# Cross-attention scores: the order and the widths of VectorE's maxima over the four score banks

## The chip, the cores and the metric

The kernel runs on one core of a Trainium2 chip. The metric is the device time of one execution in microseconds (us). Three timed runs of the kernel before gave 1125.4, 1126.61 and 1127.18 us, median 1126.61. One further execution was profiled.

## The reference, cut to what matters

The program is one decoder layer on 2 x 512 tokens of 512 channels: a self-attention with squared scores, a quantised cross-attention, a feed-forward part with one shared and eight routed experts. The change is in the cross-attention, whose keys are the 2 x 1024 context rows taken together (2048 keys), for 1024 queries and 16 heads of width 32:

```python
q = _fq_sym(q, axis=-1)
k = _fq_sym(k, axis=-1)
v = _fq_sym(v, axis=2)
attn = jnp.einsum('bhqd,bhkd->bhqk', q, k)
attn = jax.nn.softmax(attn.astype(jnp.float32), axis=-1)
attn = _fq_unsigned(attn, axis=-1)
out = jnp.einsum('bhqk,bhkd->bhqd', attn, v)
```

For each query and head the kernel needs the maximum over 2048 scores before it can take the exponential. The largest softmax value becomes exactly 255 in the unsigned quantisation, so the exponential is written straight to 8 bits, with a bias of -step x maximum + ln 255.

## The kernel before, in words

Self-attention comes first, then keys, values and queries of the cross-attention (`keys_values_queries`), then its scores (`cross_scores`), then the output projection and the experts. The change touches `cross_scores` alone.

**Units.** The work is cut into 128 units n = 16 t + h, of query tile t (0 to 7, 128 queries) and head h (0 to 15). Each engine has its own `step(t, h, n)`, and `units` (line 1259) runs it for every unit: tile 0 is written out, from unit 15 on a hardware loop covers 16 units in each of its 7 turns (unit 15 of a tile, then units 0 to 14 of the next), and the end is written out again. In the loop the values that waits compare with are held in registers. GpSimd's program is written out for all units. All queues run in order, and semaphores alone tie them together.

**Score banks.** The 2048 scores of a unit lie in four PSUM banks of 512: three in `s_a[u]`, which is there twice (u = h % 2), and one in `s_b`, which is there once. One more bank, `turned`, serves in turn for the value product of one unit and the transposed probabilities of another.

**TensorE** (`step`, line 1485), for unit n: wait until ScalarE has read `s_a` of unit n-1 (`ea_ok`); the three matmuls of `scores_a` for unit n+1 (line 1454); `values` of unit n-3, 16 small matmuls into `turned` (line 1472), after ScalarE's copy of unit n-2 has left `turned` and GpSimd has unpacked unit n-3 (`moved`, `pT_ok`); wait until ScalarE has read `s_b` of unit n (`eb_ok`), then `scores_b` for unit n+1 (line 1460); wait until VectorE has evicted the values (`out_read`, line 1499), then 8 transposes of the probabilities of unit n-1 into `turned` (line 1478).

**VectorE** (`step`, line 1420), for unit n: maximum of bank 0 of `s_a` (line 1424, 512 columns, wait `sa_ok` 2n+1); maximum of banks 1 and 2 (line 1426, 1024 columns, wait `sa_ok` 2n+2); eviction of the values of unit n-4 from `turned` (line 1431, wait `av_ok`); maximum of `s_b` (line 1439, wait `sb_ok`); maximum of the three maxima (line 1441); the bias (line 1445), which releases ScalarE (`bias_ok`). Every wait stands in front of all that follows it on this queue.

**ScalarE** (`step`, line 1393), for unit n: exponential of `s_b` with its sum (line 1406, waits `pairs_ok` for unit n-2, then `bias_ok`), exponential of `s_a` with its sum (line 1408), copy of the transposed probabilities of unit n-1 out of `turned` (line 1414, waits for the transposes).

**GpSimd** unpacks each copied unit with two casts (line 1322). In the first tile it quantises the values of one head per unit as well (lines 1307 to 1312). In later tiles it scales the outputs of the tile before. SyncE's queue issues only loads of weights in this stage.

`sa_ok` rises twice per unit: after bank 0 and after bank 2. The lines of TensorE behind this:

```python
if c != 1:
    ins.then_inc(sa_ok, 1)
```

Of the kernel before, what the change touches and what calls it, by code (L numbers as in the profile page):

```python
# [13 lines left out]
ALU = mybir.AluOpType  # L14
ACT = mybir.ActivationFunctionType
AX_X = mybir.AxisListType.X
# [672 lines left out]
def at_least(n, first):  # L689
    return not isinstance(n, int) or n >= first  # L690
# [510 lines left out]
FRONT = 3 * 512  # L1201
# [5 lines left out]
def cross_scores(nc, k_parts, v_raw, v_rstep, v_int, q_int, q_step, q_nstep, o_raw, z_sum, wp_dram, bp_dram, wp, ident16,  # L1207
# [3 lines left out]
    with ExitStack() as ctx:  # L1211
        def sb(name, shape, dt):
            return ctx.enter_context(nc.sbuf_tensor(name, shape, dt))

        def psum(name, shape, dt):
            return ctx.enter_context(nc.psum_tensor(name, shape, dt))

        def sem(name):
            return ctx.enter_context(nc.semaphore("cs_" + name))

        top = sb("cs_top", [P, 2, 3], F32)
# [6 lines left out]
        s_a = [psum(f"cs_s_a{i}", [P, FRONT], F32) for i in range(2)]  # L1228
# [3 lines left out]
        sa_ok = sem("sa_ok")  # L1232
# [9 lines left out]
        max_ok = sem("max_ok")  # L1242
# [16 lines left out]
        def units(engine, step):  # L1259
            for h in range(H - 1):  # L1260
                step(0, h, h)
            with engine.Fori(0, TT - 1) as t:
                step(t, H - 1, t * H + H - 1)
                for h in range(H - 1):
                    step(t + 1, h, t * H + H + h)
            step(TT - 1, H - 1, UNITS - 1)
            for n in range(UNITS, UNITS + LAG + 1):
                step(TT, n - UNITS, n)

        def exists(n):  # L1270
            return not isinstance(n, int) or 0 <= n < UNITS
# [4 lines left out]
        @block.sync  # L1276
        def _(sp):
            sp.wait_ge(v_done, H)
            sp.dma_start(w_raw, wp_dram.rearrange("(k p) n -> p k n", p=P)).then_inc(w_in, 16)
            sp.dma_start(bias_p[:, :], bp_dram.partition_broadcast(P)).then_inc(w_in, 16)  # L1280
            sp.wait_ge(wlo_ok, CK)
            for c in range(RAW):
                sp.dma_start(ff_raw[:, c, :], ff_dram[c, :, :]).then_inc(ff_in[c], 16)
# [134 lines left out]
        @block.vector  # L1418
        def _(v_):
            def step(t, h, n):  # L1420
                u = h % 2
                if exists(n):
                    v_.wait_ge(sa_ok, 2 * n + 1)
                    nc.vector.tensor_reduce(top[:, u, 0:1], s_a[u][:, 0:512], AX_X, ALU.max).then_inc(max_ok, 1)  # L1424
                    v_.wait_ge(sa_ok, 2 * n + 2)
                    nc.vector.tensor_reduce(top[:, u, 1:2], s_a[u][:, 512:FRONT], AX_X, ALU.max).then_inc(max_ok, 1)  # L1426
                if at_least(n, LAG + 1) and exists(n - LAG - 1):
                    head = (h - LAG - 1) % H
                    tile = t if h > LAG else t - 1
                    v_.wait_ge(av_ok, n - LAG)  # L1430
                    nc.vector.tensor_scalar(o_raw[:, tile, head * D:(head + 1) * D], turned[:, 0:D], 1.0, None,  # L1431
                                            ALU.mult).then_inc(out_read, 1)
                if exists(n):
                    if h == 0:
                        v_.wait_ge(low_heads, 3 * t + 2)
                    if h == HH:
                        v_.wait_ge(high_heads, 3 * t + 2)
                    v_.wait_ge(sb_ok, n + 1)
                    nc.vector.tensor_reduce(top[:, u, 2:3], s_b[:, :], AX_X, ALU.max).then_inc(max_ok, 1)  # L1439
                    v_.wait_ge(max_ok, 3 * n + 3)  # L1440
                    nc.vector.tensor_reduce(top1[:, u:u + 1], top[:, u, :], AX_X, ALU.max).then_inc(top_ok, 1)
                    v_.wait_ge(top_ok, n + 1)
                    if at_least(n, 2):
                        v_.wait_ge(ea_ok, n - 1)
                    nc.vector.tensor_scalar(bias[:, u:u + 1], top1[:, u:u + 1], nstep_now[:, h:h + 1], LN_PMAX,  # L1445
                                            ALU.mult, ALU.add).then_inc(bias_ok, 1)

            units(v_, step)

        @block.tensor  # L1450
        def _(pe):
            def scores_a(t, h, u):
                for c in range(FRONT // 512):
                    ins = nc.tensor.matmul(s_a[u][:, c * 512:(c + 1) * 512], q_int[0:3 * D, t, h, :],  # L1454
                                           k_parts[0:3 * D, h, c * 512:(c + 1) * 512], start=True, stop=True)
                    if c != 1:
                        ins.then_inc(sa_ok, 1)

            def scores_b(t, h):
                nc.tensor.matmul(s_b[:, :], q_int[0:3 * D, t, h, :], k_parts[0:3 * D, h, FRONT:KEYS], start=True,  # L1460
                                 stop=True).then_inc(sb_ok, 1)

            def values(t, h, n):
                head = (h - LAG) % H
                pe.wait_ge(moved, n - 1 if exists(n - 2) else UNITS)
                if not exists(n - 1):
                    pe.wait_ge(out_read, n - LAG)
                pe.wait_ge(pT_ok, 2 * (n - LAG) + 2)
                if isinstance(t, int) and (t == 0 or t == 1 and h < LAG) or head >= H - LAG:
                    pe.wait_ge(v_done, head + 1)  # L1470
                for k in range(KT):
                    ins = nc.tensor.matmul(turned[:, 0:D], pT[:, (h - LAG) % 2, k, :],  # L1472
                                           v_int[:, k, head * D:(head + 1) * D], start=(k == 0), stop=(k == KT - 1))
                ins.then_inc(av_ok, 1)

            def transposes(u):
                for k in range(PAIR_TILES):
                    ins = nc.tensor.transpose(turned[:, k * (P // 2):(k + 1) * (P // 2)].bitcast(F16),  # L1478
                                              p_int[:, u, 2 * k * P:2 * (k + 1) * P].bitcast(F16), ident16[:, :])
                ins.then_inc(pairs_ok, 1)  # L1480

            def step(t, h, n):
                u = h % 2
                following = exists(n + 1)
                next_t, next_h = t + (h + 1) // H, (h + 1) % H
                if at_least(n, 1) and exists(n - 1):
                    pe.wait_ge(ea_ok, n)
                if following:
                    scores_a(next_t, next_h, 1 - u)
                if at_least(n, LAG) and exists(n - LAG):  # L1490
                    values(t, h, n)
                if following:
                    pe.wait_ge(eb_ok, n + 1)
                    scores_b(next_t, next_h)
                if at_least(n, 1) and exists(n - 1):
                    if at_least(n, 2):
                        pe.wait_ge(moved, n - 1)
                    if at_least(n, LAG):
                        pe.wait_ge(out_read, n - LAG + 1)
                    transposes(1 - u)  # L1500

            scores_a(0, 0, 0)
            scores_b(0, 0)
            units(pe, step)
# [956 lines left out]
```

## Time and profile before

| what | value |
|---|---|
| median of three timed runs | 1126.61 us (1125.4 to 1127.18) |
| the profiled execution, its time | 1133.16 us |
| its span, first to last instruction | 1131.4 us |
| mean granted TensorE clock | 0.945 |
| busy: PE, DVE, ACT, POOL | 942.5, 756.8, 641.9, 588.3 us |
| `cross_scores`, first matmul to last eviction | 360.56 to 792.91 us |
| maxima over 512, 1024 and 512 columns, each x128 | 88.5, 155.7, 87.4 us busy |

PE is TensorE's matmuls, PEld its weight loads, DVE VectorE, ACT ScalarE, POOL GpSimd. Times in rows are us from the start of the span. In a row of the timeline the first number is the start, the second the length, and the bracket at the end tells how long the engine had been idle and what released it. A clock of 1.00 is 2.4 GHz, 0.50 is 1.2 GHz. A row of the windows gives the stretch, then each engine's busy us with its number of instructions in brackets.

### The profile page before, as it was taken

The page shows a single profiled execution, that of the slowest core. Times are in us where ns is not written, and L with a number is a line of the kernel's source. Part 1 is how long each engine was busy: PE and PEld are TensorE (multiplying, and loading weights), DVE is VectorE, ACT ScalarE, POOL GpSimd, SP SyncE. Part 2 cuts the span into 40 slices and gives each one's busy share as a digit, 9 for nine tenths or more (in the row PEclk, how much of TensorE's full clock was granted, in tenths as well). Part 3 has the DMA queues.
Part 4 walks back from the last instruction along what each step waited for, and adds up shares of the span by engine and source line. Part 5 has one row for each costly group of instructions (what it writes and reads, how often), then busy time and mean ns, then how long its engine had stood idle before and what let it go on. Part 6 is the DMA issues. An engine that isn't in the chain of part 4 may idle for free. (4 is left out here: it accounts for less than half of the span.)

```text
span 1131.4 us, 19983 instructions
## 1 busy us (share of the span) xinstructions
PE 942.5 (83%) x6993; PEld 613.2 (54%) x6993; DVE 756.8 (67%) x1375; ACT 641.9 (57%) x1024; POOL 588.3 (52%) x637
## 2 busy tenths in 40 slices
PE   4988988899986777677777777776999899999996
PEld 3753754688774334333333333333778655656565
DVE  6757747799989768899999999996535411111217
ACT  2445254376577867999999999997233012121221
POOL 1226026456632898888888878787756200000014
PEclk9989999999997656999999999998899899999999
DMA  8500001311000001001000000000022891232116
GB/s 309 202 1 2 1 1 39 112 38 37 10 1 1 1 1 48 1 0 69 15 0 0 0 0 0 0 0 1 2 80 102 327 371 60 80 107 75 56 58 203
DMA packets 24859, 68.18 MB, mean 60 GB/s; under 512 B 2722, under 2 KB 6818, under 8 KB 23778
## 3 DMA queue, kind: packets, MB, share of 16 engines
q1 hardware_dynamic: 20114, 52.48, 12.6%
q0 software_dynamic: 4400, 14.42, 4.0%
q8 instruction: 35, 0.57, 0.2%
q10 hardware_dynamic: 288, 0.52, 0.2%
q14 instruction: 22, 0.18, 0.0%
HBM read 49.07 MB, written 18.35 MB: 60 GB/s over the span
## 5 line engine op out<-in xcount | busy, mean ns | idle before, releaser
L1322 POOL CAST cs_pT<-cs_pairs 128x1024 f16<-128x1024 uint8 x256 | 258.7, 1038 | 67.0 <-ACT cs_pairs L1414 66.2
L1408 ACT ACTIVATE cs_p_int<-cs_s_a,cs_bias,cs_step_now 128x1536 uint8<-128x1536 f32 x128 | 208.9, 1632 | 0.0
L1426 DVE TENSOR_REDUCE cs_top<-cs_s_a 128x1 f32<-128x1024 f32 x128 | 155.7, 1216 | 2.7 <-PE cs_s_a L1454 2.7
L1478 PE MATMUL cs_turned<-ident,cs_p_int 128*128 128x128 f16 x1024 | 85.1, 231 | 72.9 <-DVE stage L1431 72.7
L1454 PE MATMUL cs_s_a<-k_parts,q_int 96*128 96x512 bf16 x384 | 117.3, 419 | 14.9 <-ACT cs_p_int L1408 11.5
L1478 PEld LDWEIGHTS cs_turned<-ident,cs_p_int 128*128 128x128 f16 x1024 | 65.0, 103 | 109.8 <-issue 104.5
L2307 PE MATMUL ff_h<-ff_experts,ff_zgT 128*128 x368 | 112.9, 460 | 0.9 <-ACT ff_zgT L1846 0.9
L1424 DVE TENSOR_REDUCE cs_top<-cs_s_a 128x1 f32<-128x512 f32 x128 | 88.5, 692 | 28.9 <-PE cs_s_a L1454 24.9
L1472 PEld LDWEIGHTS cs_turned<-v_int,cs_pT 128*128 128x128 f16 x2048 | 61.8, 97 | 80.7 <-issue 74.7
L1406 ACT ACTIVATE cs_p_int<-cs_s_b,cs_bias,cs_step_now 128x512 uint8<-128x512 f32 x128 | 100.7, 787 | 3.1 <-DVE cs_bias L1445 3.1
L1414 ACT COPY cs_pairs<-cs_turned 128x512 int32<-128x512 int32 x128 | 75.1, 587 | 43.8 <-PE cs_turned L1478 40.5
L1960 POOL DMA_DIRECT2D ff_zg<-slots x23 | 12.5, 542 | 167.8 <-PE ff_pc L2295 161.2
L1472 PE MATMUL cs_turned<-v_int,cs_pT 128*128 128x32 f16 x2048 | 72.4, 178 | 23.5 <-issue 14.3
L1439 DVE TENSOR_REDUCE cs_top<-cs_s_b 128x1 f32<-128x512 f32 x128 | 87.4, 683 | 2.2 <-PE cs_s_b L1460 1.9
L2307 PEld LDWEIGHTS ff_h<-ff_experts,ff_zgT 128*128 128x128 f32 x368 | 68.1, 190 | 35.5 <-issue 1.4
L2153 DVE TENSOR_TENSOR ff_run_g<-ff_run_s,ff_h 128x352 f32<-128x352 f32 x23 | 12.0, 521 | 94.0 <-ACT ff_run_s L1900 83.8
L251 POOL TENSOR_TENSOR stage<-stage,mask 128x512 f32<-128x512 f32 x32 | 40.3, 1276 | 60.8 <-ACT stage L322 60.8
L1460 PE MATMUL cs_s_b<-k_parts,q_int 96*128 96x512 bf16 x128 | 53.8, 420 | 13.9 <-ACT cs_p_int L1406 2.5
L2330 PE MATMUL ff_py<-ff_experts,ff_gT 128*128 x138 | 63.2, 593 | 0.8 <-DVE ff_gT L2111 0.8
L1900 ACT ACTIVATE ff_run_s<-ff_h 128x352 f32<-128x352 f32 x23 | 10.7, 465 | 88.5 <-PE ff_h L2307 88.5
L1454 PEld LDWEIGHTS cs_s_a<-k_parts,q_int 96*128 (+1 forms) x384 | 30.3, 104 | 49.9 <-issue 29.6
L2110 DVE COPY ff_gT<-ff_pc 128x256 f32<-128x256 f32 x23 | 9.8, 425 | 61.1 <-PE ff_pc L2318 61.1
(318 smaller groups left out, 2183.6 us busy)
## 6 DMA issues: line engine op xcount, KB each, us to landing
ff_experts<-in_experts_dram SPq DMA_DIRECT2D x8, 2176.0 KB, 12.0
slots<-sa_zero SPq DMA_DIRECT2D x1, 5888.0 KB, 24.8
ff_zg<-slots POOLq DMA_DIRECT2D x23, 256.0 KB, 2.9
run_y<-ff_yv SPq DMA_DIRECT2D x23, 256.0 KB, 2.0
ff_raw<-in_weights_dram SPq DMA_DIRECT2D x6, 768.0 KB, 5.2
ck_raw<-in_ctxT_dram SPq DMA_DIRECT2D x8, 512.0 KB, 3.4
stage<-in_cwkv_dram SPq DMA_DIRECT2D x2, 1024.0 KB, 5.0
out_dram<-x_res SPq DMA_DIRECT2D x8, 256.0 KB, 2.1
```

The lines of the kernel that those rows point to most:

```text
L1322: nc.gpsimd.tensor_copy(tiles[:, r, :, :], keys[:, r, :, :]).then_inc(pT_ok, 1)
L1406: nc.scalar.activation(p_int[:, u, FRONT:KEYS], s_b[:, :], ACT.Exp, bias=bias[:, u:u + 1], scale=step_now[:, h:h + 1], accum_out=z_now[:, ...
L1408: nc.scalar.activation(p_int[:, u, 0:FRONT], s_a[u][:, :], ACT.Exp, bias=bias[:, u:u + 1], scale=step_now[:, h:h + 1], accum_out=z_now[:, ...
L1414: nc.scalar.copy(pairs[:, 1 - u, :], turned[:, :].bitcast(I32)).then_inc(moved, 1)
L1424: nc.vector.tensor_reduce(top[:, u, 0:1], s_a[u][:, 0:512], AX_X, ALU.max).then_inc(max_ok, 1)
L1426: nc.vector.tensor_reduce(top[:, u, 1:2], s_a[u][:, 512:FRONT], AX_X, ALU.max).then_inc(max_ok, 1)
L1439: nc.vector.tensor_reduce(top[:, u, 2:3], s_b[:, :], AX_X, ALU.max).then_inc(max_ok, 1)
L1454: ins = nc.tensor.matmul(s_a[u][:, c * 512:(c + 1) * 512], q_int[0:3 * D, t, h, :], k_parts[0:3 * D, h, c * 512:(c + 1) * 512], start=True ...
L1472: ins = nc.tensor.matmul(turned[:, 0:D], pT[:, (h - LAG) % 2, k, :], v_int[:, k, head * D:(head + 1) * D], start=(k == 0), stop=(k == KT - 1))
L1478: ins = nc.tensor.transpose(turned[:, k * (P // 2):(k + 1) * (P // 2)].bitcast(F16), p_int[:, u, 2 * k * P:2 * (k + 1) * P].bitcast(F16), ...
L2307: ins = nc.tensor.matmul(out[u % 2][:, 0:I_W], zgT[:, u % 2, k, :], w, start=(k == 0), stop=(k == CK - 1))
L2330: ins = nc.tensor.matmul(py[u % 2][:, :], gT[0:rows, u % 2, j, :], w, start=(j == 0), stop=(j == DN - 1))
```

## The change

VectorE's first maximum now takes banks 0 and 1 together (1024 columns), then the values are evicted, and the maximum of bank 2 alone (512 columns) follows the eviction. TensorE's first signal of a unit moves from bank 0 to bank 1. The number of instructions on each engine and the number of signals per unit stay as they were.

```diff
                 if exists(n):
                     v_.wait_ge(sa_ok, 2 * n + 1)
-                    nc.vector.tensor_reduce(top[:, u, 0:1], s_a[u][:, 0:512], AX_X, ALU.max).then_inc(max_ok, 1)
-                    v_.wait_ge(sa_ok, 2 * n + 2)
-                    nc.vector.tensor_reduce(top[:, u, 1:2], s_a[u][:, 512:FRONT], AX_X, ALU.max).then_inc(max_ok, 1)
+                    nc.vector.tensor_reduce(top[:, u, 0:1], s_a[u][:, 0:1024], AX_X, ALU.max).then_inc(max_ok, 1)
                 if at_least(n, LAG + 1) and exists(n - LAG - 1):
                     ...
                     nc.vector.tensor_scalar(o_raw[:, tile, head * D:(head + 1) * D], turned[:, 0:D], 1.0, None,
                                             ALU.mult).then_inc(out_read, 1)
                 if exists(n):
+                    v_.wait_ge(sa_ok, 2 * n + 2)
+                    nc.vector.tensor_reduce(top[:, u, 1:2], s_a[u][:, 1024:FRONT], AX_X, ALU.max).then_inc(max_ok, 1)
                     if h == 0:
...
                 for c in range(FRONT // 512):
                     ins = nc.tensor.matmul(...)
-                    if c != 1:
+                    if c >= 1:
                         ins.then_inc(sa_ok, 1)
```

## Rows read from the trace of the kernel before

**Rows 1.** Windows: length; busy PE, PEld, DVE, ACT, POOL; clock, DMA share, GB/s.

```profile
380.00:426.00 46.00, 32.33 (x282) 16.81 (x283) 31.68 (x61) 29.95 (x51) 44.30 (x54) 0.52 0.01 1
...
430.00:441.00 11.00, 9.07 (x83) 5.01 (x82) 8.82 (x19) 8.93 (x15) 6.90 (x11) 0.50 0.10 39
441.00:784.00 343.00, 246.81 (x3029) 134.50 (x3027) 312.17 (x650) 321.69 (x541) 284.68 (x323) 1.00 0.02 7
```

**Rows 2.** Timeline of two units in tile 2, all engines, in order of time.

```profile
502.08 0.82 PE L1454 MATMUL cs_s_a<-k_parts,q_int 96*128 96x512 bf16 x3 [0.21 <-ACT cs_p_int L1408]
...
502.50 0.69 DVE L1424 TENSOR_REDUCE cs_top<-cs_s_a 128x1 f32<-128x512 f32 x1 [0.35 <-PE cs_s_a L1454]
...
502.73 0.56 PE L1472 MATMUL cs_turned<-v_int,cs_pT 128*128 128x32 f16 x16
503.11 1.22 DVE L1426 TENSOR_REDUCE cs_top<-cs_s_a 128x1 f32<-128x1024 f32 x1
...
503.40 0.39 PE L1460 MATMUL cs_s_b<-k_parts,q_int 96*128 96x512 bf16 x1
504.24 0.18 DVE L1431 TENSOR_SCALAR stage<-cs_turned 128x32 f32 x1
...
504.57 0.61 PE L1478 MATMUL cs_turned<-ident,cs_p_int 128*128 128x128 f16 x8 [0.78 <-DVE stage L1431]
...
505.10 0.82 PE L1454 MATMUL cs_s_a<-k_parts,q_int 96*128 96x512 bf16 x3
505.25 0.21 DVE L1445 TENSOR_SCALAR cs_bias<-cs_top,cs_nstep_now 128x1 f32<-128x1 f32 x1
505.29 0.59 ACT L1414 COPY cs_pairs<-cs_turned 128x512 int32<-128x512 int32 x1 [0.33 <-PE cs_turned L1478]
...
505.77 0.79 ACT L1406 ACTIVATE cs_p_int<-cs_s_b,cs_bias,cs_step_now 128x512 uint8<-128x512 f32 x1
...
506.54 1.63 ACT L1408 ACTIVATE cs_p_int<-cs_s_a,cs_bias,cs_step_now 128x1536 uint8<-128x1536 f32 x1
...
508.31 0.59 ACT L1414 COPY cs_pairs<-cs_turned 128x512 int32<-128x512 int32 x1
...
508.40 0.82 PE L1454 MATMUL cs_s_a<-k_parts,q_int 96*128 96x512 bf16 x3 [0.21 <-ACT cs_p_int L1408]
508.79 0.79 ACT L1406 ACTIVATE cs_p_int<-cs_s_b,cs_bias,cs_step_now 128x512 uint8<-128x512 f32 x1
```

**Rows 3.** Timeline of tile 0, where ScalarE waits for a bias.

```profile
365.18 1.62 ACT L1408 ACTIVATE cs_p_int<-cs_s_a,cs_bias,cs_step_now 128x1536 uint8<-128x1536 f32 x1
...
366.89 0.21 DVE L1445 TENSOR_SCALAR cs_bias<-cs_top,cs_nstep_now 128x1 f32<-128x1 f32 x1
...
366.95 1.46 PE L1454 MATMUL cs_s_a<-k_parts,q_int 96*128 96x512 bf16 x3 [1.01 <-ACT cs_p_int L1408]
367.14 0.78 ACT L1406 ACTIVATE cs_p_int<-cs_s_b,cs_bias,cs_step_now 128x512 uint8<-128x512 f32 x1 [0.25 <-DVE cs_bias L1445]
```

**Rows 4.** Timeline of the seam between two turns of the loop, VectorE.

```profile
578.40 0.69 DVE L1424 TENSOR_REDUCE cs_top<-cs_s_a 128x1 f32<-128x512 f32 x1 [0.32 <-PE cs_s_a L1454]
...
581.24 0.21 DVE L1445 TENSOR_SCALAR cs_bias<-cs_top,cs_nstep_now 128x1 f32<-128x1 f32 x1
```

**Rows 5.** Timeline of the stretch at half clock behind tile 0.

```profile
433.70 1.49 PE L1454 MATMUL cs_s_a<-k_parts,q_int 96*128 96x512 bf16 x3
...
434.37 0.69 DVE L1424 TENSOR_REDUCE cs_top<-cs_s_a 128x1 f32<-128x512 f32 x1 [0.58 <-PE cs_s_a L1454]
...
435.22 1.23 DVE L1426 TENSOR_REDUCE cs_top<-cs_s_a 128x1 f32<-128x1024 f32 x1 [0.16 <-PE cs_s_a L1454]
...
437.50 1.49 PE L1454 MATMUL cs_s_a<-k_parts,q_int 96*128 96x512 bf16 x3
```

**Rows 6.** Timeline of one unit of tile 0: eviction, and the exponential behind it.

```profile
396.13 0.19 DVE L1431 TENSOR_SCALAR stage<-cs_turned 128x32 f32<-128x32 f32 x1 [0.71 <-PE cs_turned L1472]
...
398.00 0.79 ACT L1406 ACTIVATE cs_p_int<-cs_s_b,cs_bias,cs_step_now 128x512 uint8<-128x512 f32 x1
```

## The prediction, made before the changed kernel was run

> **What bounds the kernel now.** I read the windows first. In tile 0 (380 to 426 us) GpSimd is busy for 44.30 of 46 us: it sets the pace there. Just behind tile 0 (430 to 441 us) no engine is full and the clock is 0.50. From 441 to 784 us the clock is 1.00, ScalarE is busy for 321.69 of 343 us, VectorE for 312.17, GpSimd for 284.68 [rows 1]. ScalarE at 94% looks like the bound, but its own work allows a shorter unit than is seen, so I went on to the timeline.
>
> A unit of ScalarE that waits for nothing lasts 0.77 (first exponential to second, 505.77 to 506.54) + 1.77 (to the copy, 508.31) + 0.48 (to the next first exponential, 508.79) = 3.02 us [rows 2]. Two units take 6.32 us (scores of unit n+1 start at 502.08, those of unit n+3 at 508.40). So 0.28 us per pair of units is not ScalarE's. What is it? Follow one unit from its scores. Start 502.08; first maximum 502.50 (+0.42, bank 0 is there); second maximum 503.11 (+0.61); eviction 504.24 (+1.13); transposes 504.57 (+0.33); copy 505.29 (+0.72); first exponential 505.77 (+0.48); second 506.54 (+0.77); scores into the bank that it frees 508.40 (+1.86). The sum is 6.32 us, all of the pair's time, without a gap [rows 2]. The other parity comes out the same: scores 505.10, and 505.10 + 0.42 + 0.61 + 1.13 + 0.33 + 0.72 + 0.48 = 508.79, where its exponential starts. **The loop is a chain of latencies through the eviction**, and the two parities run such chains side by side. The bias is not on it: it starts at 505.25 and ScalarE takes it up at 505.77, 0.52 us later [rows 2].
>
> The stretch behind tile 0, at 1.2 GHz, is a shorter ring: scores 433.70, second maximum 435.22 (it waits for bank 2, idle 0.16), eviction, transposes, next scores 437.50, 3.80 us for one unit [rows 5].
>
> **The change, part by part.**
>
> *The eviction comes earlier.* It stands behind one maximum of 1024 columns instead of 512 and 1024. That takes 0.61 us off its way. The first maximum has to wait for bank 1 as well. No row waits for bank 1 at full clock; three score matmuls take 0.82 us and one takes 0.39, so a bank follows the last by (0.82 - 0.39)/2 = 0.215 us [rows 2]. Bounds: 0, and 0.43 (two banks). I take 0.215, since half clock shows banks evenly spaced: the third is ready 435.22 - 434.37 = 0.85 us behind the first [rows 5], 0.425 per bank, twice 0.2125. The eviction is then 0.42 + 0.215 + 1.13 = 1.765 us behind the scores instead of 2.16. The values must be in `turned` by then: their matmuls start at 502.73 and last 0.56, so they are done at 503.29, and the eviction would come at 503.85 [rows 2], 0.56 us of cover. The ring through the eviction falls to 6.32 - 0.395 = 5.925 us.
>
> The Trainium skill, page "TensorE: Matmul & The Clock Gate", section "Back-to-back issue gap", gives 216 ns for an isolated 512-column matmul and about 131 ns in a sustained stream. By the second figure bank 1 would be ready 0.085 us sooner and the estimate would fall by another 4.5 us; this trace's spacing agrees with the first.
>
> *The bias comes later.* The same instructions run on VectorE, in another order, so its work per unit is unchanged: from the first maximum to the bias 505.25 - 502.50 = 2.75 us [rows 2], with the third maximum (0.61) now between eviction and `s_b`. But all of it starts 0.215 us later. The bias starts 0.42 + 0.215 + 2.75 = 3.385 us behind the scores, and nothing behind it hides this any more. How soon does ScalarE follow? In the loop the trace never shows it waiting for the bias; the bound from above is 0.52 us [rows 2]. In tile 0 it does wait: bias 366.89, exponential 367.14, 0.25 us [rows 3]. I take 0.25: it is the same pair of instructions and a true wait. Below it there is no row; the bias itself lasts 0.21, which is the lower end. The new ring is 3.385 + 0.25 + 0.77 + 1.86 = 6.265 us. It is longer than the ring through the eviction (5.925) and than twice ScalarE's floor (6.04), so **it decides**. The pair goes from 6.32 to 6.265, 0.055 us less. The last units at half clock, counted below, end near 445 us, so there are (784 - 445)/6.32 = 53.6 pairs: **-2.9 us**.
>
> *Seams of the loop.* In the first unit of a turn the bias is 581.24 - 578.40 = 2.84 us behind the first maximum, not 2.75 [rows 4]. Before, the 0.52 us covered that. Now it is on the ring: 0.09 x 7 turns = **+0.6 us** (bounds 0 and, if both parities pay, 1.3).
>
> *Half clock behind tile 0.* The ring of 3.80 us needed bank 2; it now needs bank 1, 0.425 us sooner: 3.375. The bias ring, with banks at 0.425, is 0.67 + 0.425 + 2.75 + 0.25 + 0.77 + 1.86 = 6.725 for two, 3.36 for one. So some 0.40 us for each of three full units between 430 and 445: **-1.2 us** (bounds -0.4 and -1.7) [rows 5].
>
> *Tile 0.* GpSimd is 96% busy, so it costs nothing as long as VectorE and ScalarE stay within GpSimd's step of 4.6 us [rows 1]. Here the eviction waits for late values (idle 0.71), so the third maximum comes on top of the way to the exponential: eviction to bias 504.24 to 505.25 = 1.01 [rows 2], + 0.61 + 0.25 = 1.87; measured now 396.13 to 398.00 = 1.87 [rows 6]. It just fits; and were it 0.1 later, GpSimd's queue would cover it. The very first unit, at half clock, starts its long maximum 0.425 later and saves 0.61 - 0.425 of wait for bank 2: its bias is 0.19 us later, and the whole tile with it: **+0.2 us**.
>
> *Nothing else moves.* No DMA is issued or moved, on any queue. VectorE's queue has, behind the new wait for bank 2, only the maxima that need it; bank 2 is ready at 502.50 + 0.43 = 502.93, long before 503.85. GpSimd has 58 us to spare in the 343 [rows 1]. The tail of the stage follows the last exponential.
>
> **Sum:** -2.9 + 0.6 - 1.2 + 0.2 = -3.3 us. Against the profiled execution: span 1131.4 to 1128.1, its time 1133.16 to 1129.9. That execution lay 0.6% above the median of the runs shown (1126.61). I subtract from the median: 1123.3 us, -0.29%. I count 0.2% (2.3 us) as what a measurement of this kernel can tell from no change.
>
> **Rivals.**
>
> *A dearer release in the loop (no difference).* Waits in the loop compare with registers. TensorE's release by ScalarE shows it: 365.18 to 366.95 = 1.77 us in tile 0, 506.54 to 508.40 = 1.86 in the loop [rows 2, 3], 0.09 more. If the release by the bias pays 0.09 too, the pair is 6.355: +0.035 x 53.6 = +1.9, and the total +1.9 + 0.6 - 1.2 + 0.2 = +1.5 us, 1128.1. Against it: VectorE's release by bank 0 is 0.42 in the loop, with a register as well, and I see no sign that this one is dearer. The forecast falls to no gain at a release of 0.25 + 3.3/53.6 = 0.31 us.
>
> *The bias becomes the bound at a high price (slower).* Same place, release between the two ends, say 0.43 us, because the exponential, which needs the bias as an operand, has two waits in the loop. Then the pair is 6.445, +0.125 x 53.6 = +6.7, in all +6.3 us, 1132.9. It is slower by more than 0.2% from a release of 0.36 us. For it: the loop never shows less. Against it: the loop never had reason to.
>
> *The clock falls (slower).* TensorE now idles at other places: less ahead of the transposes (0.78 us, idle now [rows 2]), more ahead of the scores. If a third of the 343 us ran at 1.2 GHz with units of 3.375 instead of 3.13, that is 343/3 x 0.078 = +8.9 us, in all +5.6, 1132.2. Against it: clock 1.00 over the 343 us with TensorE busy for 72% of it [rows 1], and busy time per unit is unchanged.
> The Trainium skill, same page, section "A second HAM failure mode: psum-queue depth-cycling", says that small idle gaps between groups of 512-column matmuls that cycle through PSUM banks make the clock go back and forth. By that rule this loop would do so already; the trace does not agree, it holds 1.00.
>
> *The change does not do what it says (no difference).* If the values of unit n-4 were late by over 0.56 us, the eviction would wait for them and the third maximum behind it. The eviction's ring has another 0.34 us to spare, so the time would move only from 0.9 us on: near 1126.
>
> **How the numbers follow.** Forecast 0.62, dearer release 0.19, high price 0.08, clock 0.03, late values 0.03, and 0.05 for a large gain (bank 1 visible at once: -0.215 x 53.6 = -11.5 us on top, 1111.8; no row speaks for it). The forecast's own range goes from the lower release (0.21: -2.1 us) to a release of 0.29 (+2.1), 1121.2 to 1125.4, and a median of three moves by 1 us. The range reaches from 1120.3 to 1128.6: it takes in the dearer release and late values, and leaves out the two slower rivals and the large gain. Faster by over 0.2%: 0.62 + 0.05, less 0.05 for the forecast's part above 1124.4, 0.62. Within 0.2%: that 0.05 + 0.19 + 0.03, 0.27. Slower: 0.08 + 0.03, 0.11.
>
> **What would show it.** In the profile after: first maximum 0.635 us behind the scores and 1216 ns long; eviction 1.77 behind; transposes at 2.10; copy without idle time before it; the bias 3.385 behind, and then a row of the exponential with idle time released by the bias, 0.25 us behind its start. Pairs of 6.265 us, gaps between 3.02 and 3.25. Units of 3.4 us at 430 to 441. The prediction is wrong if the bias-to-exponential time is 0.31 us or more, if the second maximum's wait shows, or if the clock leaves 1.00 in the loop.

## The result, and the profile after

The changed kernel took 1125.51 us in the median of 20 runs (1123.49 to 1128.26). The kernel before, run beside it, took 1129.13 us (20 runs, 1125.4 to 1135.81). The ratio is 0.9968, 95% interval [0.9955, 0.9981]: 0.32% faster, 3.6 us. Predicted were -0.29% and -3.3 us. The profiled execution has a span of 1121.7 us, 9.7 less than before. Most of that difference is not the change's. The windows of the kernel before, then of the changed one, cut at the borders of the stage (length, then busy PE, PEld, DVE, ACT, POOL, then clock, DMA share, GB/s):

```profile
0.00:360.50 360.50, 311.33 (x2144) 226.75 (x2144) 279.23 (x388) 184.68 (x254) 137.50 (x125) 0.97 0.17 59
360.50:792.90 432.40, 310.01 (x3584) 167.59 (x3584) 373.35 (x768) 382.39 (x642) 360.60 (x418) 0.90 0.03 9
792.90:1131.40 338.50, 321.21 (x1265) 218.89 (x1265) 104.24 (x220) 74.83 (x128) 90.16 (x94) 0.97 0.36 127
```

```profile
0.00:357.90 357.90, 308.75 (x2144) 226.37 (x2144) 279.17 (x388) 184.46 (x254) 137.37 (x125) 0.98 0.17 59
357.90:786.80 428.90, 302.85 (x3584) 173.01 (x3584) 368.06 (x768) 383.98 (x642) 360.04 (x418) 0.90 0.02 9
786.80:1121.70 334.90, 320.38 (x1265) 217.80 (x1265) 103.96 (x219) 74.53 (x128) 90.38 (x94) 0.98 0.36 128
```

The stage itself went from 432.4 to 428.9 us, 3.5 us less. The stages around it, in which nothing was changed, differ by 2.6 and 3.6 us. That is the scatter of single executions, and why only the rows of the stage are read in what follows.

Two units of tile 2, to be laid beside [rows 2]:

```profile
503.50 0.82 PE L1454 MATMUL cs_s_a<-k_parts,q_int 96*128 96x512 bf16 x3 [0.68 <-ACT cs_p_int L1408]
...
504.14 1.22 DVE L1424 TENSOR_REDUCE cs_top<-cs_s_a 128x1 f32<-128x1024 f32 x1 [0.43 <-PE cs_s_a L1454]
504.16 0.56 PE L1472 MATMUL cs_turned<-v_int,cs_pT 128*128 128x32 f16 x16
...
505.28 0.18 DVE L1429 TENSOR_SCALAR stage<-cs_turned 128x32 f32 x1
505.38 0.68 DVE L1433 TENSOR_REDUCE cs_top<-cs_s_a 128x1 f32<-128x512 f32 x1
...
505.61 0.61 PE L1478 MATMUL cs_turned<-ident,cs_p_int 128*128 128x128 f16 x8 [0.56 <-DVE stage L1429]
505.98 0.68 DVE L1439 TENSOR_REDUCE cs_top<-cs_s_b 128x1 f32<-128x512 f32 x1
...
506.33 0.58 ACT L1414 COPY cs_pairs<-cs_turned 128x512 int32<-128x512 int32 x1
...
506.89 0.21 DVE L1445 TENSOR_SCALAR cs_bias<-cs_top,cs_nstep_now 128x1 f32<-128x1 f32 x1
...
507.13 0.78 ACT L1406 ACTIVATE cs_p_int<-cs_s_b,cs_bias,cs_step_now 128x512 uint8<-128x512 f32 x1 [0.22 <-DVE cs_bias L1445]
...
507.90 1.62 ACT L1408 ACTIVATE cs_p_int<-cs_s_a,cs_bias,cs_step_now 128x1536 uint8<-128x1536 f32 x1
...
509.51 0.58 ACT L1414 COPY cs_pairs<-cs_turned 128x512 int32<-128x512 int32 x1
...
509.75 0.82 PE L1454 MATMUL cs_s_a<-k_parts,q_int 96*128 96x512 bf16 x3 [0.67 <-ACT cs_p_int L1408]
```

Read it as a ring: scores 503.50, first maximum +0.64, bias +2.75, first exponential +0.24, second +0.77, scores again +1.85, together 6.25 us. It closes without a gap, and it runs through the bias. The bracket of the exponential, "0.22 <-DVE cs_bias", is the wait that the loop never showed before. The eviction is 1.78 us behind the scores, the transposes 2.11, and the copy at 506.33 has no idle time before it: this branch now has slack, 0.80 us pass from the copy to the exponential where 0.48 would do [rows 2].

The waits of the loop say the same. First the kernel before, from 441 to 784 us, then the changed one, from 441 to 778 us (total us, times, longest):

```profile
PE cs_turned L1478 <- DVE stage L1431: 68.9, 108, 0.9
...
ACT cs_pairs L1414 <- PE cs_turned L1478: 18.3, 56, 0.8
...
PE cs_s_a L1454 <- ACT cs_p_int L1408: 10.4, 53, 0.3
```

```profile
PE cs_s_a L1454 <- ACT cs_p_int L1408: 40.1, 82, 0.8
...
PE cs_turned L1478 <- DVE stage L1429: 27.0, 56, 0.6
...
ACT cs_p_int L1406 <- DVE cs_bias L1445: 12.0, 50, 0.4
ACT cs_pairs L1414 <- PE cs_turned L1478: 2.4, 6, 0.5
```

ScalarE's wait for the transposes is gone (18.3 to 2.4 us), and a wait for the bias has come (none to 12.0 us). TensorE's idle time has moved from the transposes (68.9 to 27.0 us) to the scores (10.4 to 40.1 us).

Where the 3.5 us of the stage came from, from its first scores to the start of the first exponential of units 16, 20 and 127 (behind unit 127 both kernels take 8.8 us to the end of the stage):

| from unit to unit | before | after | difference | predicted |
|---|---|---|---|---|
| first scores to 16 (tile 0, GpSimd's pace) | 360.56 to 430.71 | 357.95 to 428.57 | +0.5 | +0.2 |
| 16 to 20 (half clock before) | 430.71 to 445.49 | 428.57 to 441.09 | -2.3 | -1.2 |
| 20 to 127 (the loop) | 445.49 to 784.09 | 441.09 to 777.98 | -1.7 | -2.9 + 0.6 |

The last two are off in opposite directions, and the clock is in both. Behind tile 0 the changed kernel had full clock from its unit 18 on (windows of the changed kernel):

```profile
427.00:441.00 14.00, 10.84 (x122) 6.33 (x123) 12.96 (x28) 12.46 (x21) 10.96 (x15) 0.87 0.13 46
441.00:778.00 337.00, 240.24 (x2996) 140.00 (x2994) 306.46 (x643) 319.45 (x537) 280.57 (x320) 0.97 0.02 7
```

The clock was 0.87 there, against 0.50 in the stretch before the change [rows 1]. But the loop is at 0.97 instead of 1.00. The timeline shows where: behind the seams of tiles 3, 5 and 7 two units or so ran at 1.2 GHz, here the first of them.

```profile
528.69 0.82 PE L1454 MATMUL cs_s_a<-k_parts,q_int 96*128 96x512 bf16 x3 [0.83 <-ACT cs_p_int L1408]
...
531.61 1.48 PE L1454 MATMUL cs_s_a<-k_parts,q_int 96*128 96x512 bf16 x3
...
532.70 1.22 DVE L1424 TENSOR_REDUCE cs_top<-cs_s_a 128x1 f32<-128x1024 f32 x1 [0.41 <-PE cs_s_a L1454]
...
538.41 0.82 PE L1454 MATMUL cs_s_a<-k_parts,q_int 96*128 96x512 bf16 x3 [0.23 <-ACT cs_p_int L1408]
```

Three score matmuls take 1.48 us instead of 0.82, and the first maximum starts 1.09 us behind them instead of 0.64.

### The profile page after: what moved, and what is told of

It reads as the page before. It is cut to its first block and busy times, and to the rows that moved or that the text cites. A ratio compares the mean times of both kernels' runs of the same rounds, so it can differ in the third digit from the quotient of the medians.

```text
span 1121.7 us, 19983 instructions
## 1 busy us (share of the span) xinstructions
PE 932.0 (83%) x6993; PEld 617.2 (55%) x6993; DVE 751.2 (67%) x1375; ACT 643.0 (57%) x1024; POOL 587.8 (52%) x637
## 3 DMA queue, kind: packets, MB, share of 16 engines
q1 hardware_dynamic: 20114, 52.48, 12.5%
## 5 line engine op out<-in xcount | busy, mean ns | idle before, releaser
L1472 PEld LDWEIGHTS cs_turned<-v_int,cs_pT 128*128 128x128 f16 x2048 | 67.2, 97 | 64.3 <-issue 48.0
L2307 PEld LDWEIGHTS ff_h<-ff_experts,ff_zgT 128*128 128x128 f32 x368 | 68.9, 192 | 36.3 <-issue 2.9
```

The lines of the kernel that those rows point to most:

```text
L2307: ins = nc.tensor.matmul(out[u % 2][:, 0:I_W], zgT[:, u % 2, k, :], w, start=(k == 0), stop=(k == CK - 1))
```

## The experiments

The theory to be tested: two rings run side by side, one through the eviction, transposes and copy, one through the bias; the longer decides; the change shortened the first by 0.4 us and lengthened the second by 0.215, and now the second decides. The rivals: the eviction or ScalarE still decides; VectorE's work decides; the gain is the clock's.

All ratios are to the kernel before, run on the same chip in the same job, with 95% intervals.

**One maximum per bank.** VectorE starts with bank 0 again, but evicts behind bank 1.

```diff
-                    v_.wait_ge(sa_ok, 2 * n + 1)
-                    nc.vector.tensor_reduce(top[:, u, 0:1], s_a[u][:, 0:1024], AX_X, ALU.max).then_inc(max_ok, 1)
+                    v_.wait_ge(sa_ok, 3 * n + 1)
+                    nc.vector.tensor_reduce(top[:, u, 0:1], s_a[u][:, 0:512], AX_X, ALU.max).then_inc(max_ok, 1)
+                    v_.wait_ge(sa_ok, 3 * n + 2)
+                    nc.vector.tensor_reduce(top[:, u, 1:2], s_a[u][:, 512:1024], AX_X, ALU.max).then_inc(max_ok, 1)
...
-                    if c >= 1:
-                        ins.then_inc(sa_ok, 1)
+                    ins.then_inc(sa_ok, 1)
```

> The changed kernel, but banks 0 and 1 get a maximum each (512 columns), so VectorE starts when bank 0 is there: order bank 0, bank 1, eviction, bank 2, last bank, maximum of four. Theory (the ring through the bias decides: scores, first maximum, bias, exponentials, scores again, 6.26 us per pair in the changed kernel): the first maximum starts 0.42 us behind the scores instead of 0.64, one more start costs 0.09 us (two of 512 take 0.61 + 0.61 where one of 1024 takes 1.13), so the bias is 0.12 us earlier, the pair 6.14 us, still above ScalarE's floor of 6.04 or less: 0.12 x 53 = some 6 us below the changed kernel, ratio to the kernel before about 0.991. Rival (the eviction or ScalarE decides now): no difference to the changed kernel, 0.997. Rival (VectorE's work decides): 0.09 us more per unit, 128 x 0.09 = 11 us above the changed kernel, 1.007.

Measured: 1116.84 us, ratio 0.9898 [0.9874, 0.9922]. Timeline, one pair in tile 2:

```profile
503.00 0.82 PE L1456 MATMUL cs_s_a<-k_parts,q_int 96*128 96x512 bf16 x3 [0.57 <-ACT cs_p_int L1408]
...
503.43 0.69 DVE L1424 TENSOR_REDUCE cs_top<-cs_s_a 128x1 f32<-128x512 f32 x1
504.03 0.68 DVE L1426 TENSOR_REDUCE cs_top<-cs_s_a 128x1 f32<-128x512 f32 x1
...
504.63 0.18 DVE L1431 TENSOR_SCALAR stage<-cs_turned 128x32 f32 x1
...
506.23 0.21 DVE L1447 TENSOR_SCALAR cs_bias<-cs_top,cs_nstep_now 128x1 f32<-128x1 f32 x1
...
506.48 0.78 ACT L1406 ACTIVATE cs_p_int<-cs_s_b,cs_bias,cs_step_now 128x512 uint8<-128x512 f32 x1 [0.18 <-DVE cs_bias L1447]
...
509.10 0.82 PE L1456 MATMUL cs_s_a<-k_parts,q_int 96*128 96x512 bf16 x3 [0.57 <-ACT cs_p_int L1408]
```

The bias is 3.23 us behind the scores instead of 3.39, and the pair lasts 6.10 us instead of 6.25. One instruction more on VectorE made the kernel faster: VectorE's work is not the bound, and the rival of 1.007 falls. ScalarE's work is not the bound either, as the pair got shorter with the same work on ScalarE. This run does not separate the two rings, for the eviction too comes earlier, 1.63 us behind the scores instead of 1.78. The kernel that evicts behind bank 0, below, does.

**The first maximum waits for bank 2.** The cost of the later start is doubled.

```diff
-                    v_.wait_ge(sa_ok, 2 * n + 1)
+                    v_.wait_ge(sa_ok, 2 * n + 2)
```

> The changed kernel, but its first maximum (banks 0 and 1) waits for the signal of bank 2: the cost of the later start is doubled, 0.43 us behind bank 0 instead of 0.215. Theory (the bias ring decides): each pair 0.215 us longer, 6.475 us, in the loop 0.215 x 53 = 11 us above the changed kernel, ratio to the kernel before about 1.007; copies still without idle time before them in one of two units. Rival (the eviction's ring decides, or ScalarE): the eviction is at 1.98 us behind the scores, still earlier than in the kernel before (2.16), so at most the changed kernel's time plus nothing, 0.997.

Measured: 1159.0 us, ratio 1.0272 [1.0238, 1.0306]. Slower as the theory said, but by 2.7% where 0.7% was expected. Two units at full clock fit: scores 495.70 to 502.17, 6.47 us. But the next scores, and the windows, show what came on top:

```profile
495.70 0.82 PE L1454 MATMUL cs_s_a<-k_parts,q_int 96*128 96x512 bf16 x3 [0.68 <-ACT cs_p_int L1408]
...
502.17 0.82 PE L1454 MATMUL cs_s_a<-k_parts,q_int 96*128 96x512 bf16 x3 [0.68 <-ACT cs_p_int L1408]
...
505.29 1.49 PE L1454 MATMUL cs_s_a<-k_parts,q_int 96*128 96x512 bf16 x3
```

```profile
480.00:760.00 280.00, 203.69 (x2299) 116.69 (x2296) 235.07 (x493) 244.40 (x411) 217.86 (x249) 0.85 0.02 9
```

The clock is 0.85. Every third unit or so has its scores at 1.2 GHz, 1.49 us for three matmuls. That the clock is what came on top was tested by itself below.

**Only the widths.** The eviction goes back behind both maxima.

```diff
                     nc.vector.tensor_reduce(top[:, u, 0:1], s_a[u][:, 0:1024], AX_X, ALU.max).then_inc(max_ok, 1)
+                    v_.wait_ge(sa_ok, 2 * n + 2)
+                    nc.vector.tensor_reduce(top[:, u, 1:2], s_a[u][:, 1024:FRONT], AX_X, ALU.max).then_inc(max_ok, 1)
...
-                    v_.wait_ge(sa_ok, 2 * n + 2)
-                    nc.vector.tensor_reduce(top[:, u, 1:2], s_a[u][:, 1024:FRONT], AX_X, ALU.max).then_inc(max_ok, 1)
```

> Only the widths of the change (first maximum over banks 0 and 1, second over bank 2), the eviction back behind both maxima. Theory (two rings, the longer decides): the eviction is 0.64 + 1.13 + 0.61 = 2.38 us behind the scores, 0.22 later than in the kernel before, its ring 6.325 + 0.215 = 6.54 us against 6.26 of the bias ring; +0.215 x 53 = +11 us, ratio 1.010; the exponential follows the copy by 0.48 us again, and the bias is not waited for. Rival (the place of the eviction does not matter, the gain is from the widths or from the clock behind tile 0): the time of the changed kernel, 0.997.

Measured: 1138.53 us, ratio 1.0082 [1.0061, 1.0104]. From the timeline:

```profile
507.45 0.82 PE L1454 MATMUL cs_s_a<-k_parts,q_int 96*128 96x512 bf16 x3
...
509.83 0.18 DVE L1431 TENSOR_SCALAR stage<-cs_turned 128x32 f32 x1
...
510.88 0.59 ACT L1414 COPY cs_pairs<-cs_turned 128x512 int32<-128x512 int32 x1 [0.26 <-PE cs_turned L1478]
...
513.99 0.82 PE L1454 MATMUL cs_s_a<-k_parts,q_int 96*128 96x512 bf16 x3
```

The eviction is 2.38 us behind the scores, the copy waits for the transposes again, the pair is 6.54 us: the ring through the eviction, 0.215 longer than before. So the widths alone cost 0.8%, and the move of the eviction on top of them is what pays. The clock was 1.00 from 480 to 760 us.

**Only the move, and further.** Bank 0, eviction, banks 1 and 2, last bank.

```diff
-                    nc.vector.tensor_reduce(top[:, u, 0:1], s_a[u][:, 0:1024], AX_X, ALU.max).then_inc(max_ok, 1)
+                    nc.vector.tensor_reduce(top[:, u, 0:1], s_a[u][:, 0:512], AX_X, ALU.max).then_inc(max_ok, 1)
...
-                    nc.vector.tensor_reduce(top[:, u, 1:2], s_a[u][:, 1024:FRONT], AX_X, ALU.max).then_inc(max_ok, 1)
+                    nc.vector.tensor_reduce(top[:, u, 1:2], s_a[u][:, 512:FRONT], AX_X, ALU.max).then_inc(max_ok, 1)
...
-                    if c >= 1:
+                    if c != 1:
                         ins.then_inc(sa_ok, 1)
```

> Only the move of the change, further than the change makes it: order bank 0 (512 columns), eviction, banks 1 and 2 (1024 columns), last bank. VectorE starts 0.42 us behind the scores, the eviction could come at 1.03 us, but the values are written only some 0.60 us behind the start of their matmuls, at 1.25 us. Theory (the bias ring decides, the eviction has slack): the eviction waits 0.2 us for the values, the bias comes 1.25 + 0.10 + 1.13 + 0.71 + 0.20 = 3.39 us behind the scores as in the changed kernel (3.39), pair 6.27 us, ratio about 0.997, with the eviction 0.5 us earlier and nothing gained by it. Rival (the eviction still sets the pace): 0.5 us less per pair down to ScalarE's floor, some 11 us below the changed kernel, 0.987. Rival (waits for values that show on VectorE cost more than their length): slower than the kernel before.

Measured: 1140.65 us, ratio 1.012 [1.0097, 1.0142]. The expected 0.997 missed. From the timeline:

```profile
511.62 0.82 PE L1454 MATMUL cs_s_a<-k_parts,q_int 96*128 96x512 bf16 x3 [0.86 <-ACT cs_p_int L1408]
...
512.28 0.56 PE L1472 MATMUL cs_turned<-v_int,cs_pT 128*128 128x32 f16 x16
...
512.99 0.19 DVE L1429 TENSOR_SCALAR stage<-cs_turned 128x32 f32 x1 [0.25 <-PE cs_turned L1472]
```

The eviction waits for the values, as expected, but comes 0.71 us behind the start of their matmuls, not 0.60. With it the bias comes later, 3.52 us behind the scores (508.28 to 511.80) instead of 3.39, and the pair is 6.39 us instead of 6.27. That is worth 0.12 x 53 = 6 us. The eviction is 0.4 us earlier than in the changed kernel, and the pair follows the bias: 3.52 + 0.25 + 0.77 + 1.85 = 6.39. So the rival in which the eviction still sets the pace falls here. The rest of the miss had to be elsewhere; the clock from 480 to 760 us was 0.89.

**TensorE's idle time filled.** To tell the clock from the waits, one more matmul per unit was given to TensorE: the last bank's scores are computed twice into the same bank, and the second one signals. The output is the same. It was put on five kernels.

```diff
-                nc.tensor.matmul(s_b[:, :], q_int[0:3 * D, t, h, :], k_parts[0:3 * D, h, FRONT:KEYS], start=True,
-                                 stop=True).then_inc(sb_ok, 1)
+                for _ in range(2):
+                    ins = nc.tensor.matmul(s_b[:, :], q_int[0:3 * D, t, h, :], k_parts[0:3 * D, h, FRONT:KEYS], start=True,
+                                           stop=True)
+                ins.then_inc(sb_ok, 1)
```

In the changed kernel TensorE's longest idle gap ahead of scores, 0.83 us, becomes 0.65 us by it.

On the kernel whose first maximum waits for bank 2:

> The kernel in which the first maximum waits for bank 2, with one more matmul per unit on TensorE: the scores of the last bank are computed twice into the same bank, and only the second signals. That fills some 0.2 us of TensorE's idle time per unit; VectorE needs this bank only some 0.5 us later. Theory (that kernel's ratio of 1.027 instead of 1.007 is the clock, which showed 0.85 between 480 and 760 us and groups of units at 1.2 GHz; the added wait itself costs 0.215 us per pair): if the added work holds the clock at 1.00, pairs are 6.47 us throughout and the ratio is about 1.007, some 20 us less with more work. Rival (the wait costs more by itself): 1.027 or above.

Measured: 1139.58 us, ratio 1.0086 [1.0061, 1.011], pairs of 6.47 us. Against the unfilled kernel (1.0272) some 20 us are gone, with more work. The window from 480 to 760 us went from 0.85 to

```profile
480.00:760.00 280.00, 209.02 (x2476) 113.43 (x2477) 244.00 (x514) 254.30 (x429) 225.66 (x261) 0.98 0.02 9
```

So most of what this kernel lost beyond its 0.215 us per pair was the clock's.

On the changed kernel:

> The changed kernel with the same second matmul of the last bank per unit. Theory (the dips of the clock behind three of seven seams are all that the clock takes from the change): no dip, pairs 6.26 us, 1 to 2 us below the changed kernel, ratio 0.995 or 0.996. Rival (TensorE or the last bank is on the path): 0.2 us per unit more, 25 us above.

Measured: 1121.31 us, ratio 0.9933 [0.9909, 0.9957]. The dips behind the seams are gone:

```profile
480.00:760.00 280.00, 209.50 (x2583) 116.95 (x2583) 253.35 (x537) 264.80 (x448) 235.18 (x272) 1.00 0.02 9
```

A turn of the loop lasts 50.21 us (scores of unit 63 at 575.88, of unit 79 at 626.09), against 50.60 in the kernel before. A turn of the unfilled changed kernel with a dip lasted 50.72 (unit 47 at 522.27, unit 63 at 572.99), one without it 50.21. So a dip costs up to 0.5 us. From unit 20 to unit 127 the filled kernel gained 2.75 us on the kernel before, the unfilled one 1.7.

The dips do not account for all of the ratio. The median is 5.2 us below that of the unfilled kernel in the same job (1126.55), where 1 to 2 us were expected, and in the profiles the first exponentials of units 0 and 127 are closer by only 0.4 to 0.8 us. Where the rest lies is not shown.

On the kernel before, to see what filling does without the change:

> The kernel before with the second matmul of the last bank per unit: how much of the gain of the filled kernels is the filling alone. Theory (the kernel before loses to the clock only in tile 0 and just behind it, its loop runs at 1.00): pairs stay at 6.325 us, the units behind tile 0 come to full clock sooner, 0.4 us saved in some 3 or 4 of them: 1 to 2 us, ratio 0.998 to 0.999, so most of the filled changed kernel's 0.993 belongs to the change. Rival (the filling itself is worth 0.3%, whatever the order): 0.996 or below.

Measured: 1123.71 us, ratio 0.9974 [0.9951, 0.9997]. Pairs stay at 6.32 us; its units 16 to 20 take 13.5 us instead of 14.8. The point lies between the two expectations, and the interval holds both 0.996 and 0.999, so the size of this part is not settled. From unit 20 to unit 127 the two profiles differ by 0.2 us, so it lies outside the loop.

With both kernels filled, the clock of the loop is 1.00 in both. The estimate of the change by the two ratios is 0.9933 / 0.9974 = 0.996, and from unit 20 to unit 127 it is 335.85 against 338.43 us, 2.6 us less. So in the loop the change gains without the clock's help.

On the order with the early eviction:

> The order bank 0, eviction, banks 1 and 2, last bank, with the second matmul of the last bank. Theory (of its 1.012, one part is the clock, 0.89 between 480 and 760 us, the other the eviction that waits for the values: it comes 1.37 us behind the scores, not 1.25, so the bias is 3.52 and the pair 1.37 + 2.15 + 0.25 + 2.62 = 6.39 us): with the clock at 1.00 the pairs are 6.39 us, 0.065 above the kernel before, +3.5 us in the loop, seams and half clock as in the changed kernel, ratio 1.001 to 1.004. Rival (the stalled eviction costs more than its length): 1.010 or above at a clock of 1.00.

Measured: 1132.23 us, ratio 1.0044 [1.0027, 1.006], clock 0.99, pairs of 6.39 us. So of that kernel's 1.012 the filling, with the clock from 0.89 to 0.99, gave back about 0.008, and about 0.004 is left for the later bias and the seams. That accounts for the miss above.

On the kernel with one maximum per bank:

> The kernel with one maximum per bank and the second matmul of the last bank. Theory: pairs stay at 6.10 us, the dips go, 1 to 3 us below the kernel with four maxima (0.990), so 0.988. Rival (VectorE has no slack for the last bank any more, since its maximum starts 0.15 us sooner behind the scores): 0.990 or above.

Measured: 1114.36 us, ratio 0.987 [0.9842, 0.9898], the lowest of all, with pairs of 6.10 us and clock 1.00. Its interval overlaps that of the same kernel unfilled, so here the filling may be worth nothing. VectorE's maximum of the last bank still found its scores in time.

**The changed kernel again.**

> The changed kernel once more, for a second profile and a second ratio beside the others. Theory: ratio 0.997, pairs 6.26 us away from the seams, the exponential 0.25 us behind the bias; if the clock's dips behind the seams are a property of the kernel, they are there again behind some seams; if they were an accident of one execution, the clock is 1.00 from 480 to 760 us.

Measured: 1126.55 us, ratio 0.9982 [0.9963, 1.0]. The interval overlaps the first one and reaches 1.0; the two points are 0.3 and 0.2%. In its profile the units 16 to 20 take 12.5 us as in the first, and the clock from 480 to 760 us is again 0.97, with dips behind three seams (tiles 2, 6 and 7; here a row of the first two).

```profile
485.24 1.23 PE L1454 MATMUL cs_s_a<-k_parts,q_int 96*128 96x512 bf16 x3
...
686.40 1.49 PE L1454 MATMUL cs_s_a<-k_parts,q_int 96*128 96x512 bf16 x3
```

The dips belong to the kernel; which seams they follow varies.

## Why the prediction was right or wrong

- *What bounds the kernel* (the ring through the eviction, no engine): right. The widths alone moved it by the 0.215 us per pair that the ring says.
- *The eviction comes earlier*: right, 1.78 us behind the scores for 1.765, and bank 1 costs 0.215 us at full clock (first maximum at +0.64 for +0.635). The cover was put too high at 0.56 us: an eviction that waits comes 0.71 us behind the start of the values' matmuls, not at their end, so 0.4 us were left. It was enough.
- *The bias comes later and decides*: right. Away from the seams the release is 0.24 to 0.25 us in the loop as in tile 0; pairs 6.25 us for 6.265. That excludes the dearer release and the high price, the two largest rivals, for the body of the loop. ScalarE's floor, which I put at 3.02 us, was not one. The copy starts 507.90 to 509.51 = 1.61 us behind the second exponential when its transposes are long done, not 1.77, so the floor is 0.77 + 1.61 + 0.48 = 2.86. I had read "no idle time in the bracket" as "waits for nothing". The copy at 508.31 did wait: its transposes start at 507.59, 0.72 us ahead of it, the same time as from 504.57 to 505.29, and the chain of the other parity in the prediction runs through them. It did not matter, as the floor did not decide.
- *Seams of the loop*: right in kind, mis-sized. The bias is later by the 0.09 us reckoned (522.91 to 525.74 is 2.83), but in this first unit of a turn its release is dearer as well, 0.33 us for 0.25. So a seam costs 0.17 us, not 0.09, and the pair across it lasts 6.43 us. The other pairs, 0.01 us shorter than reckoned, make up for it: the turn without a dip takes 50.21 us for 50.60 - 8 x 0.055 + 0.09 = 50.25. The two rows of the release:

```profile
525.74 0.21 DVE L1445 TENSOR_SCALAR cs_bias<-cs_top,cs_nstep_now 128x1 f32<-128x1 f32 x1
...
526.07 0.78 ACT L1406 ACTIVATE cs_p_int<-cs_s_b,cs_bias,cs_step_now 128x512 uint8<-128x512 f32 x1 [0.39 <-DVE cs_bias L1445]
```

- *Half clock behind tile 0*: the mechanism was there, the term was mis-sized, 2.3 us for 1.2. I reckoned with three units at half clock, a shorter ring each. In the run the clock itself was back after unit 17 instead of unit 20. Both profiles of the changed kernel have it so, but there is one profile of the kernel before, so it is not shown that the change brought it.
- *Tile 0*: right in kind, +0.5 for +0.2. The first exponential comes 4.01 us behind the first scores instead of 3.84, which is the 0.2; the other 0.3 lies in the units behind it. The exponential follows the bias at 0.25 us there, and GpSimd keeps the pace, with 44.29 busy of the 46 us from 380 to 426.
- *The clock falls*, given 0.03 and argued against with the busy time per unit, which is unchanged: as a rival with its size (a third of the loop, +8.9 us) it did not come, but the clock did leave 1.00 in the loop, which was named as a sign of a wrong prediction. It cost 1.0 us in the first profile and 1.4 in the second, read against the filled kernel. The argument that the clock held at an unchanged busy share was wrong. TensorE is busy for 200.50 of 280 us after and was for 202.42 before, and yet the clock is 0.97. What did change is where its idle time lies (ahead of the scores 0.2 us before, 0.67 after). By the Trainium skill, "TensorE: Matmul & The Clock Gate", section "A second HAM failure mode: psum-queue depth-cycling", short idle times between groups of matmuls, when they come often enough, make the clock go back and forth between its two levels. The traces agree in part: the kernel before has such gaps in every unit, up to 0.8 us, and held 1.00 in the loop; the changed one has them elsewhere, 0.83 us at a seam, and shows the dips. Neither the place nor the length of a gap is enough by itself. All seams of the changed kernel have the gap of 0.83 us, and only some a dip. And the kernel that evicts behind bank 0 had 0.6 to 0.9 us ahead of the scores of every unit from 28 to 72 and ran them at full clock before the clock fell (its windows):

```profile
470.00:610.00 140.00, 92.79 (x1232) 58.78 (x1230) 127.98 (x263) 129.06 (x219) 119.30 (x136) 1.00 0.04 17
610.00:760.00 150.00, 116.76 (x1257) 68.20 (x1255) 131.03 (x271) 134.38 (x226) 114.53 (x134) 0.80 0.00 0
```

So the total was met in part by luck. The stage took 3.5 us less where 3.3 were predicted, but the half clock gave 1.1 us more than reckoned, the dips in the loop took 1.0, the rest of the loop gave 0.4 more, and tile 0 took 0.3. The two largest errors, both by the clock, cancelled. What the filling shows is that the clock can be held by more work on TensorE. What sets a dip off, and why some seams are followed by one and others are not, stays open.

## What to carry to other kernels

When no engine is full, add up one turn of the loop by the timeline, branch by branch, from the resource that is handed back to the one that waits for it. A branch that is shortened helps only down to the length of the next one, so reckon that one too before the edit: here 0.395 us taken off one branch gave 0.07, and the next step was to start the other branch earlier, by one more instruction. Look at the granted clock by stretch after every reordering on another engine. An edit that only moves TensorE's idle time can cost more by the clock than by its wait, and then a redundant matmul in the idle time can pay.

## What the runs showed that I had not expected

- A redundant 512-column matmul per unit made four of four kernels with a clock below 1.00 in the loop faster, by 0.3 to 1.9% (0.9898 to 0.987, 0.9968 or 0.9982 to 0.9933, 1.012 to 1.0044, 1.0272 to 1.0086). The intervals of the first pair overlap, so that one may be nothing; those of the second overlap at their edge with the first measurement of the unfilled kernel and do not with the one of the same job.
- An added wait of 0.215 us per unit on VectorE, which never touches TensorE's work, took the clock of the loop from 0.97 to 0.85 and cost three times its own length (1.0272 against 0.9968 is 34 us; 0.215 x 53 is 11).
- Some releases take 0.08 to 0.1 us more in the loop, where waits compare with a register, than in the written-out units: scores behind the second exponential 1.86 against 1.77 [rows 2, 3]; the waiting eviction 0.71 against 0.62 (787.16 to 787.78, in the written-out end of the kernel before). The release by the bias does not, 0.25 us in both, except in the first unit of a turn, where it takes 0.33. Why it differs is not shown.
